# PE's first pass: three units of the loop walked twice, with tile 0's transposes in the first walk

### What does this kernel compute?

```python
interactions = jnp.einsum('bfd,bgd->bfg', embeddings, embeddings)
flat_interactions = interactions[:, _TRIU_I, _TRIU_J]      # k=1: 351 pairs
flat_embeddings = embeddings.reshape(B, -1)
return jnp.concatenate([flat_embeddings, flat_interactions], axis=1)
```

### What does the change do?

The body of a unit becomes the function `pass_unit`. The units (0, 0), (0, 1) and (1, 0) go into an inner loop over w, which runs twice in the first pass (i = 0) and once in the others. In its first walk (w = 0) the body of each of the three units is branched over, and PE does something else in its place: at the first it waits for the identity, at the second it makes the transposes of tile 0's first half, at the third those of its second half. In the second walk the three units are done as before. The other five units follow outside the inner loop. The matmuls and their order are the same.

```diff
--- before.py
+++ after.py
@@ -233,31 +233,45 @@
                                                    ident[0:used, 0:used])
                     last.then_inc(tr_filled, 1)
 
-            pe.wait_ge(consts_ready, 1)
-            for u in range(units):
-                pe.wait_ge(tile0_part[u], 16)
-                transpose_unit(0, u, u)
+            def pass_unit(m, g, r, p, i):
+                with pe.If(p == 0):
+                    transpose_next(m + 1, m, g, r, i)
+                with pe.Else():
+                    if m + 1 < SUPER:
+                        transpose_next(SUPER + m + 1, m, g, r, i)
+                    else:
+                        with pe.If(r == 0):
+                            transpose_next(0, m, g, r, i)
+                if m == 0 and g == 0:
+                    with pe.If(i == 0):
+
+                        for s in range(2):
+                            pe.sem_inc(tr_copied[s], 2 * units // 2)
+                    with pe.Else():
+                        turn(units + 2, i, i - 1)
+                gram_products(m, g, i)
+
+            twice = ((0, 0), (0, 1), (1, 0))
             with pe.Fori(0, rounds) as r:
                 with pe.Fori(0, 2) as p:
                     i = r * 2 + p
+
+
+                    with pe.Fori(i != 0, 2) as w:
+                        for n, (m, g) in enumerate(twice):
+                            with pe.If(w == 0):
+                                if n == 0:
+                                    pe.wait_ge(consts_ready, 1)
+                                else:
+                                    for u in range(per_half * (n - 1), per_half * n):
+                                        pe.wait_ge(tile0_part[u], 16)
+                                        transpose_unit(0, u, u)
+                            with pe.Else():
+                                pass_unit(m, g, r, p, i)
                     for m in range(SUPER):
                         for g in range(gram_units):
-                            with pe.If(p == 0):
-                                transpose_next(m + 1, m, g, r, i)
-                            with pe.Else():
-                                if m + 1 < SUPER:
-                                    transpose_next(SUPER + m + 1, m, g, r, i)
-                                else:
-                                    with pe.If(r == 0):
-                                        transpose_next(0, m, g, r, i)
-                            if m == 0 and g == 0:
-                                with pe.If(i == 0):
-
-                                    for s in range(2):
-                                        pe.sem_inc(tr_copied[s], 2 * units // 2)
-                                with pe.Else():
-                                    turn(units + 2, i, i - 1)
-                            gram_products(m, g, i)
+                            if (m, g) not in twice:
+                                pass_unit(m, g, r, p, i)
             turn(turn_fill(supers - 1, 0), 0, supers - 1, last=True)
 
         def run_copies(eng, copy, me):
```

### Where does the old version spend its time?

How to read it: one execution, slowest core, us unless ns; L and a number is a source line. 1 busy time by engine, 2 the same in 40 slices (tenths; PEclk the granted TensorE clock), 3 DMA queues, 4 the chain that set the end, 5 groups by cost and what they waited for, 6 DMA issues and landing times.

```text
span 147.5 us, 5826 instructions
## 1 busy us (share of the span) xinstructions
PE 124.9 (85%) x2584; PEld 115.3 (78%) x2584; DVE 74.3 (50%) x179; ACT 69.7 (47%) x152; POOL 8.2 (6%) x18
## 2 busy tenths in 40 slices
PE   0899594967587999999998999999998999999640
PEld 0898594956576899989997899999987999999540
DVE  4144634327163646656563663746556566563540
ACT  3153370633353715565647337375565265644420
POOL 3000000000000033000000060000000400000000
PEclk9999999999999999999999999999999999999998
DMA  5999999999999999999999999999999999999965
GB/s 143 398 436 440 417 424 417 432 431 357 427 424 427 409 430 418 424 426 436 424 416 431 420 420 424 414 436 420 435 420 427 420 416 389 417 410 420 431 265 199
DMA packets 6633, 59.63 MB, mean 404 GB/s; under 512 B 961, under 2 KB 1497, under 8 KB 2784
## 3 DMA queue, kind: packets, MB, share of 16 engines
q1 hardware_dynamic: 5712, 57.34, 93.4%
q0 software_dynamic: 912, 2.16, 3.9%
HBM read 28.31 MB, written 31.19 MB: 403 GB/s over the span
## 4 chain that ended last, share of the span: by engine, by line
PE 81%; issue 7%; ACT 3%; DVE 3%; DMA 2%; DVEq 0%
PE gram_ps L216 38%; PE tr_ps L192 35%; PE tr_ps L232 8%; DMA tile_x<-in_x_dram 2%; DVE pairs L316 2%; ACT gram L299 1%; ACT xT L270 1%; ACT gram L294 1%; DVE gram L282 0%; ACT gram L278 0%; DVEq L47 0%; DVEq L309 0%
## 5 line engine op out<-in xcount | busy, mean ns | idle before, releaser
L192 PE MATMUL tr_ps<-ident,tile_x 128*128 128x128 f32 x432 | 56.8, 285 | 9.1 <-issue 4.5
L216 PE MATMUL gram_ps<-xT 128*53 128x52 f32 x2048 | 57.9, 214 | 5.6 <-issue 5.5
L216 PEld LDWEIGHTS gram_ps<-xT 128*53 128x53 f32 x2048 | 53.5, 129 | 11.2 <-issue 10.8
L192 PEld LDWEIGHTS tr_ps<-ident,tile_x 128*128 128x128 f32 x432 | 49.3, 146 | 11.4 <-issue 9.9
L270 ACT COPY xT<-tr_ps 128x512 f32<-128x512 f32 x64 | 39.3, 640 | 38.6 <-PE tr_ps L192 38.0
L270 DVE COPY xT<-tr_ps 128x384 f32<-128x384 f32 x64 | 34.6, 558 | 37.5 <-PE tr_ps L192 35.0
L294 DVE COPY gram<-gram_ps 117x416 f32<-117x416 f32 x16 | 9.5, 592 | 22.3 <-PE gram_ps L216 22.3
L299 DVE COPY gram<-gram_ps 26x416 f32<-26x416 f32 x32 | 18.7, 584 | 0.8
L294 ACT COPY gram<-gram_ps 117x416 f32<-117x416 f32 x15 | 7.6, 505 | 22.0 <-PE gram_ps L216 22.0
L232 PE MATMUL tr_ps<-ident,gram 117*128 117x117 f32 x104 | 14.0, 285 | 2.5 <-DVE gram L282 1.3
L232 PEld LDWEIGHTS tr_ps<-ident,gram 117*128 117x128 f32 x104 | 12.6, 207 | 4.0 <-DVE pairs L316 1.5
(11 more groups left out here) (5 smaller groups left out, 0.6 us busy)
## 6 DMA issues: line engine op xcount, KB each, us to landing
out_dram<-tile_x SPq DMA_DIRECT2D x16, 1728.0 KB, 34.4
tile_x<-in_x_dram SPq DMA_DIRECT2D x14, 1728.0 KB, 18.4
out_dram<-pairs POOLq DMA_DIRECT2D x3, 658.1 KB, 12.3
tile_x<-in_x_dram SPq DMA_DIRECT2D x3, 448.0 KB, 4.2
tile_x<-in_x_dram SPq DMA_DIRECT2D x1, 896.0 KB, 7.5
tile_x<-in_x_dram SPq DMA_DIRECT2D x1, 832.0 KB, 9.0
out_dram<-pairs SPq DMA_DIRECT2D x1, 702.0 KB, 4.3
tile_x<-in_x_dram SPq DMA_DIRECT2D x1, 384.0 KB, 5.7
```

The lines of the kernel that those rows point to most:

```text
L192: last = nc.tensor.transpose(tr_ps[fill % 2][:, half, f - f0, :], tile_x[slot][:, f, :], ident[:])
L216: last = nc.tensor.matmul(gram_ps[g][HALF_ROW * h:HALF_ROW * h + half_rows, q, 0:half_cols], two.rearrange("p b f -> p (b f)")[:, 1:HALF * ...
```

### How fast was the old version?

| | |
|---|---|
| time, median of 3 runs | 149.36 us (149.2 to 149.73) |
| the profiled execution's own time | 149.34 us |
| its span | 147.5 us |
| PE busy | 124.9 us, 85% of the span, 2584 matmuls |
| DVE busy, ACT busy | 74.3 us, 69.7 us |
| DMA | 59.63 MB, mean 404 GB/s |
| chain that ended last | PE 81%, issue 7%, ACT 3%, DVE 3%, DMA 2% |
| instruction queue of the DMA (q8) | 6 packets, 0.10 MB |

### Did it help?

The edit cost 0.79% of the run time.

The kernel after takes 150.62 us (median of 22 runs, 149.66 to 151.76) against 149.46 us for the kernel before (22 runs). The ratio is 1.0079, with a 95% interval of 1.0056 to 1.0102: slower by 0.8%, where 1.3% faster had been forecast. Executions over 1.5% above the fastest of the same kernel are left out of the ratios given here, but not of the medians. The execution profiled after took 150.82 us, with a span of 149.0 us.

The account below looks back on a forecast made before the run. PE's stream was taken to bound the kernel, nearly level with the DMA. Stalls of 3.5 us less about 0.5 and 0.2 end PE about 2.8 us earlier; less 0.8 for the last store, 2.0 us gain: 147.4 us, range 146.0 to 149.5.

Parts of the forecast that it names:

- the stops of PE's first pass: PE's first pass: four gaps of 1.36 to 2.39 us read as loop code loading; early branches remove two, 3.5 us.
- 0.5 us would be lost to the third block of code: PE's first pass: the third block's code may come late, costing about 0.5 us.
- branches and registers cost 0.2 us in all: PE's loop: its registers and branches in four passes cost perhaps 0.2 us.
- PE ends 2.8 us earlier: PE's end: stalls of 3.5 us go, less about 0.5 and 0.2 us, so about 2.8 us earlier.
- this moves the last store and so the end, until the DMA limits: End of kernel: time taken from PE's first pass moves its last turn and last store by as much; gain 2.0 us.
- at most 3.3 us to be had: Last two slices: 1.71 MB at 420 GB/s takes 4.1 us in place of 7.4, capping the gain.
- The sum: PE about 2.8 us earlier, less 0.8 us for the slower last store: 2.0 us gain, within the DMA's 3.3 us.
- the last store take 4.3 us alone: Last store: 702 KB takes 4.3 us alone, and would run slower beside the last tile stores; 0.8 us taken off.
- the DMA's own work stays the same: DMA: not stated in the prediction, which refilled the last two slices' 1.71 MB at 420 GB/s.
- The way named as the strongest to the other side: PE: fetched code not kept, or jumps stall 2 us in tile 0; 1.5 us later, 150.9 us; slower 0.12.

### Why was the prediction wrong?

The main cause of the 0.8%: after the change PE's second turn is finished 2.8 us earlier, and GpSimd issues the second large store of `pairs` at 82.42 us instead of 85.21. The packets of this store then start at 86.95 us instead of 89.25, while tile 7's store is still on every DMA engine, and the slowest engine ends tile 7's store at 92.5 us instead of 90.9. It is 1.5 us late to the end. With the kernel after unchanged but for this one store and the three small transfers behind it, issued 2.3 us later (84.62 instead of 82.33), the time went from 150.35 to 149.37 us, against 149.66 us for the kernel before on the same chip. Holding all three stores back gave the same 149.37 us, so with the second held the other two add nothing that shows.

Point by point, as the prediction had it:

- That the stops of PE's first pass are code brought in on first reach, and that touching it by branches early takes away two of them: right. The 1.53 us at 16.89 us and the 2.01 us at 23.29 us are gone. The first two packets of the instruction queue start at 4.44 and 9.97 us, where they started at 16.09 and 22.85 us. The stops of the pass sum to 3.4 us against 8.4 us. The Trainium skill says in "Runtime: NRT & Kernel Launch", section "Instruction fetch mechanics", that code is refilled in blocks of 16 KiB, 256 instructions, and that a taken branch to a block outside a window of two must wait for a fetch. By the first part of that rule, the traces agree: the instruction queue carried 6 packets of 16 KiB, 0.10 MB, in both kernels. The window of two is not borne out: the loop was walked four times, and that queue carried nothing after the sixth packet, which started at 48.7 us in the kernel before and at 44.6 in the kernel after.
- That 0.5 us would be lost to the third block of code: its stop did not grow. The three stops that stay sum to 3.39 us, against 4.82 us for the last three of the kernel before. But the loop's own first transposes start at 10.74 us against 10.27, 0.47 us later, for which nothing had been allowed. The first half of tile 1 lands on its last engine at 10.6 us instead of 10.1, and the early packets of code are near; no run separates that.
- That branches and registers cost 0.2 us in all: too small by far. The stops ahead of the second, third and fourth pass sum to 3.01 us against 1.44, 1.6 us more. From the first turn to the issue of the last store, which leaves the first of these stops out, the kernel before takes 93.3 us (49.35 to 142.66) and the kernel after 94.6 (45.85 to 140.44).
- That PE ends 2.8 us earlier: right mechanism, 2.2 us in fact. 1.6 us of what was won in the first pass went to the granted clock. It was at the lower of its two levels, 1.2 and not 2.4 GHz, for part of 32 to 40 us (0.88 and 0.70 in the two halves), after PE had worked almost without a stop from 10.7 to 26 us and then stopped for 0.98 and 2.12 us. The forecast had no such term. In the kernel after with its second store held, whose PE program is the same, the clock did not fall there.
- That this moves the last store and so the end, until the DMA limits, with at most 3.3 us to be had and 2.0 us forecast: this is the first step that failed. The sum took the 16 DMA engines as one pipe and filled the idle part of the last two slices. But a store is done when its slowest engine is, and that engine had no idle time to fill. In the kernel before it ended the last tile store at 145.0 us, 3.4 us behind the first engine, and then wrote its 2.0 us share of the last store. With the last store freed from PE altogether and issued 25 us earlier, the kernel before took 149.37 us against 149.54 (ratio 0.9983, 0.995 to 1.0017), though the idle part was then filled: 361 GB/s in place of 265 in the last slice but one of the 40 into which the page cuts the span. PE's end was worth nothing that shows. Nor does the last store take 4.3 us alone, as the sum had it: it is issued at 142.66 us, 2.3 us before the slowest engine is done with tile 15. The Trainium skill's "Perfetto Trace Analysis", section "What "DMA-bound" means", lists specific DMA engines among the things that can bind such a kernel. By that rule the trace agrees, with the 3.4 us between first and last engine.
- That the DMA's own work stays the same: never said, but the sum rests on it, and it is the step that turned no change into a loss. Moving PE moved the stores that follow its turns. The rate from 88 to 92 us fell from 419 to 382 GB/s, the last engine's part of tile 7's store came 1.6 us later, so that the load of tile 15, which waits for it, was issued at 92.9 us and not at 91.3, and the slowest engine ended the last tile store at 146.5 us and not at 145.0. The last store's 8.0 us in place of 4.3 is this wait behind the tile stores and not a cost of its own: with the last store freed from PE the kernel after still took 150.94 us (ratio 1.0102, 1.0062 to 1.0141).
- The way named as the strongest to the other side put 150.9 us on code stops that stay or come anew in PE. The number came near, but its cause didn't occur: PE ended earlier, not later.

Three rivals fell. That the early fetches of code, among the first loads, cost the time: with PE halted for 2 us in the first pass, behind those fetches, the kernel after took 149.48 and 149.72 us in two forms, level with the kernel before. That PE's own busier schedule costs it: with PE untouched and only the stores held, the loss was gone, and PE's end was as early (the last store issued at 140.16 us, 140.31 us without the hold). That it is GpSimd's first small transfer, which one of the halts had also moved: in the kernels with held stores it goes out at 1.82 us as in the kernel after, and the loss was gone.

Shown is that the moment of this store makes the difference. That it is the sharing with tile 7's store is read from one trace of each kernel. Open is why the store should cost more beside a tile store than beside loads. The Trainium skill says in "DMA: Bandwidth & Descriptors", section "Issuing engines are not separate DMA queues", that transfers issued from different engines run on the same 16 DMA engines and interleave. That fits the fact that a store from GpSimd can delay SyncE's, but it does not explain the sign. No run here tells whether the small rows of `pairs`, writes to neighbouring parts of the output, or the uneven share of some engines does it.

### What carries over to other kernels?

When the DMA is busy from start to end, ask for each engine's last completion and not for the mean share: a half-empty last slice isn't room for a transfer whose slowest engine is already full. Before speeding up a compute engine there, list the transfers that its results trigger, and look at what each will meet on the queues when it comes some microseconds earlier. A cheap test is to hold one transfer back and leave everything else as it is; here issuing one store 2.3 us later made the kernel 1 us faster. And ask what else waits at the end: here PE 0.8 us later than in the kernel before already set the end, while PE 2.2 us earlier gained nothing.

### What did the runs show that was not expected?

- The loop of PE was walked four times and its code fetched once. Six packets of instructions (0.10 MB) cover the whole run, the last at 48.7 us or earlier, and the five stops of 1.07 to 2.39 us of the kernel before come only in the first pass. Ahead of every later pass PE stops for 0.87 to 1.15 us with the inner loop, where it stopped for 0.34 to 0.64 us before the change.
- A delay as small as 1.1 us goes with the two levels of time: second stores issued at 82.3 to 83.0 us went with 150.2 to 151.2 us, those at 84.1 us or later with 149.1 to 149.9 us, one profiled run of each kernel.
- The DMA engines drift apart over the run. The first load was done within 0.5 us on all engines in the kernel before. The last tile store ended 3.4 us later on the slowest engine than on the fastest in the kernel before, and 4.6 us later in the kernel after.
- With 120 matmuls left out of PE's first pass PE was later, not earlier, in the one trace there is, with stops of 2.85 and 2.26 us and a clock of 0.78 of full speed from 28 to 44 us. That run, of 152.1 us, was one of the three longest of ten.
